# The last row tiles of a slab in a four-layer graph kernel: where the splits of h stand, which engine converts, and what is split ahead

### Which function is being tuned?

```python
h = relu(layernorm(x));  x = x + (adj/rowsum) @ h @ W_in + (adj.T/colsum) @ h @ W_out
h = relu(layernorm(x));  x = x + (adj.T @ h) * (1/colsum)[:, None]
h = relu(layernorm(x));  x = x + concat([h, adj @ h], axis=1) @ W2
h = relu(layernorm(x));  y = silu((adj @ h) @ W3 + b);  x = x + silu((adj @ y) @ W3 + b)
```

### Which lines change?

In every slab the `hi` of the last four transposed tiles goes ACT for q = 29 and 30 and DVE for q = 28 and 31; before it was 29 and 31 on ACT in the first three slabs, and 29, 30 and 31 in the last. In the last slab the two halves of an h split move from the end of tile u = 1 to tile u = 2, behind the natural `hi` and `lo` of tile u = 3. The `lo` of the next pass's first tile is issued on DVE in tile q = 31, ahead of that tile's own conversion, and ACT's waits for the first four tiles of that pass become finer.

```diff
         def hi_on_act(q, last):
+            if q >= SLOTS - 4:
+                return q in (SLOTS - 3, SLOTS - 2)
             return q % 4 != 0 if last else q % 2 == 1
...
(ACT, slab)
                         natural_hi(J, q + 1, first)
+                    if last and u == 2 and q // 4 >= 3:
+                        split_group(1, q // 4 - 3)
...
-                    if last and u == 1 and q // 4 >= 3:
-                        split_group(1, q // 4 - 3)
...
(ACT, chunk)
-                        if k == 0:
-                            act.wait_ge(nat_used, SL * SLOTS)
-                        if k == 2:
-                            act.wait_ge(t_used, SL * SLOTS)
+                        if k < 2:
+                            act.wait_ge(nat_used, SL * SLOTS - 1 + k)
+                        else:
+                            act.wait_ge(t_used, SL * SLOTS - 3 + k)
...
(DVE, slab)
                         natural_lo(J, q + 1)
+                    if last and u == 2 and I >= 3:
+                        split_group(1, I - 3)
+                    if last and q == SLOTS - 1:
+                        chunk_lo(0, 0)
...
-                    if last and u == 1 and I >= 3:
-                        split_group(1, I - 3)
...
+            def chunk_lo(oc, k):
+                dve.wait_ge(a_hi, oc * T + k + 1)
+                dve.tensor_tensor(lo_at(PLACES1[k]), tile1(oc, k), f32(hi_at(PLACES1[k])),
+                                  ALU.subtract).then_inc(a_lo, 1)
...
(DVE, chunk)
-                    dve.wait_ge(a_hi, oc * T + k + 1)
-                    dve.tensor_tensor(lo_at(PLACES1[k]), tile1(oc, k), f32(hi_at(PLACES1[k])),
-                                      ALU.subtract).then_inc(a_lo, 1)
+                    if not (lead and k == 0):
+                        chunk_lo(oc, k)
```

### What did one profiled run look like?

The page is one execution under the profiler, slowest core; times in us unless marked ns, Lnnn a source line. Parts: engine busy times, 40 slices in busy tenths (PEclk is TensorE's granted clock), DMA queues, the critical chain, the costliest instruction groups (busy, mean ns, idle before and its releaser), DMA issues.

```text
span 1248.7 us, 16403 instructions
## 1 busy us (share of the span) xinstructions
PE 1231.1 (99%) x6124; PEld 1026.7 (82%) x6124; DVE 978.7 (78%) x1262; ACT 891.4 (71%) x1474; POOL 131.7 (11%) x164
## 2 busy tenths in 40 slices
PE   8999999999999999999999999999999999999998
PEld 7888888888888887778888888888887888888886
DVE  7998777787777888998989989565647954549887
ACT  5777777777777887888888787565537844458774
POOL 2000000000000322202222222020101000000000
PEclk9999999999999999999999999999999999999999
DMA  9777777878887988899889999675657975768794
GB/s 308 286 292 286 284 275 270 294 267 285 298 300 280 333 290 304 315 359 346 319 327 347 342 350 352 244 286 204 244 192 245 358 254 214 265 247 303 292 385 165
DMA packets 116687, 362.17 MB, mean 290 GB/s; under 512 B 5760, under 2 KB 12672, under 8 KB 116608
## 3 DMA queue, kind: packets, MB, share of 16 engines
q1 hardware_dynamic: 112384, 359.03, 79.0%
q10 hardware_dynamic: 4224, 2.10, 0.6%
HBM read 291.90 MB, written 69.21 MB: 289 GB/s over the span
## 4 chain that ended last, share of the span: by engine, by line
PE 87%; DVE 6%; ACT 3%; POOL 1%; issue 1%; DMA 1%; SPq 0%; ACTq 0%; DVEq 0%; POOLq 0%
PE psP L1156 22%; PE psT L1156 11%; PE psP L1158 11%; PE psT L1205 8%; PE psQ L1156 7%; PE psT L1158 5%; PE psQ L1130 5%; PE psQ L1132 4%; PE psQ L1131 4%; PE psQ L1158 3%; PE psE L1167 3%; DVE lo L1071 1%; DVE lo L919 1%; DVE lo L1042 1%; ACT hi L621 1%
## 5 line engine op out<-in xcount | busy, mean ns | idle before, releaser
L1071 DVE TENSOR_TENSOR lo<-raw,hi 128x1024 fp32r<-128x1024 f32 x231 | 278.3, 1231 | 102.3 <-ACT hi L725 101.8
L725 ACT ACTIVATE hi<-raw 128x1024 fp32r<-128x1024 f32 x231 | 241.0, 1057 | 125.6 <-PE psP L1158 69.4
L919 DVE TENSOR_TENSOR lo<-stage,hi 128x1024 fp32r<-128x1024 f32 x128 | 156.2, 1221 | 69.0 <-ACT hi L621 68.1
L1156 PE MATMUL psP<-hi,h_hi 128*128 128x512 f32 x496 | 166.2, 416 | 4.2 <-DVE lo L850 4.0
L850 DVE TENSOR_TENSOR lo<-raw,hi 128x1024 fp32r<-128x1024 f32 x128 | 155.8, 1217 | 3.7 <-ACT hi L586 3.7
L613 ACT ACTIVATE stage<-psT 128x512 f32<-128x512 f32 x256 | 148.9, 587 | 10.4 <-PE psT L1205 10.1
L1156 PE MATMUL psP<-lo,h_hi 128*128 128x512 f32 x496 | 154.5, 393 | 0.0
L1158 PE MATMUL psP<-hi,h_lo 128*128 128x512 f32 x496 | 153.5, 391 | 0.0
L621 ACT ACTIVATE hi<-stage 128x1024 fp32r<-128x1024 f32 x72 | 76.2, 1058 | 99.6 <-PE psQ L1132 99.3
L586 ACT ACTIVATE hi<-raw 128x1024 fp32r<-128x1024 f32 x128 | 134.3, 1049 | 6.5 <-DMA raw<-in_adj_dram 3.6
L1042 DVE TENSOR_TENSOR lo<-raw,hi 128x1024 fp32r<-128x1024 f32 x104 | 124.9, 1232 | 11.6 <-ACT hi L693 11.1
(11 more groups left out here) (203 smaller groups left out, 2024.8 us busy)
## 6 DMA issues: line engine op xcount, KB each, us to landing
raw<-adjT_scratch SPq DMA_DIRECT2D x144, 1024.0 KB, 5.0
raw<-in_adj_dram SPq DMA_DIRECT2D x122, 1024.0 KB, 7.4
adjT_scratch<-stage SPq DMA_DIRECT2D x64, 1024.0 KB, 5.2
keep<-in_adj_dram SPq DMA_DIRECT2D x4, 1024.0 KB, 11.8
keep<-adjT_scratch SPq DMA_DIRECT2D x3, 1024.0 KB, 4.9
raw<-in_adj_dram SPq DMA_DIRECT2D x4, 512.0 KB, 6.5
out_dram<-x ACTq DMA_DIRECT2D x8, 256.0 KB, 4.3
acc<-adjT_scratch SPq DMA_DIRECT2D x1, 1024.0 KB, 6.9
```

The lines of the kernel that those rows point to most:

```text
L725: act.activation(hi_at(place2(n)), tile2(n), ACT.Copy).then_inc(a_hi, 1)
L919: dve.tensor_tensor(lo_t, t_dst(q), f32(hi_t), ALU.subtract).then_inc(t_lo, 1)
L1071: dve.tensor_tensor(lo_at(place2(n)), tile2(n), f32(hi_at(place2(n))), ALU.subtract).then_inc(a_lo, 1)
L1156: pe.matmul(dst[:, b, :], wh, m[:, half[b]], start=opens, stop=False)
```

### How long did it take before?

| | |
|---|---|
| median of 3 runs | 1251.53 us (1251.39 to 1255.62) |
| profiled execution, its own time | 1250.52 us |
| its span | 1248.7 us |
| PE busy | 1231.1 us (99%) |
| DVE busy | 978.7 us (78%) |
| ACT busy | 891.4 us (71%) |
| mean granted TensorE clock | 0.998 of full speed |
| PE busy, 480 to 500 us | 19.40 of 20 us |
| PE busy, 500 to 520 us | 19.39 of 20 us |
| DVE busy, 500 to 520 us | 19.85 of 20 us |
| ACT, `hi` of a transposed tile (line 621) | 1058 ns |
| DVE, the same (line 886), 400 to 500 us | 694 ns |

### What happened to the run time?

About level: a run takes 0.28% less time than it did.

Over 12 runs of each kernel, taken together, the changed kernel took 1251.53 us (1247.27 to 1253.39) and the kernel before 1254.41 us (1248.13 to 1256.69). The ratio is 0.9972, with a 95% interval from 0.9959 to 0.9985: 3.5 us faster, between 1.9 and 5.1 us. The span of the profiled execution is 1245.4 us (1247.27 us its own time), against 1248.7 us.

The account below looks back on a forecast made before the run. TensorE was taken as the bound, busy for 1231.1 of 1248.7 us, so only its waits could be won back: 2.0 + 0.9 = 2.9 us off 1251.5 gives 1248.6 us, 8 times in 10 between 1246.0 and 1252.5 us.

Parts of the forecast that it names:

- the order of the h splits: Last slab: h_lo no longer ahead of the next row tile's lo, ending five TensorE waits; 2.0 us back.
- the slab ends: First three slabs' ends: VectorE converts the last transposed tile sooner, ending TensorE's 0.2 us waits; 0.7 us back in all.
- the end of the last slab: Last transposed tile's lo sooner, next pass's first lo using idle VectorE time; TensorE's 0.2 us wait taken back.
- the other side: Moved h_lo and chunk lo make TensorE wait instead: about 1.7 us more, 1253.2 us; slower by over 0.5%: 0.03.
- Its other half: Last slab: h_lo delays the transposed tile's lo at u = 2 by 0.68 us in five row tiles.
- The second tile of the next pass: Second tile of chunk 0: TensorE's 0.6 us wait stays, its lo behind the addition to acc; no gain.

### Why was the prediction right, and where it was mis-sized?

**What sets the time.** The forecast took TensorE as the bound and counted only waits of TensorE as gain: 2.9 us, within 0.5% of before. The kernel came out faster by 3.5 us (1.9 to 5.1), within 0.5%, and the same order of instructions on one chip with nearly equal starts showed 3.9 us. The forecast time of 1248.6 us starts from 1251.5 us, the median of three runs of the kernel before; over 12 runs that kernel takes 1254.41 us, and the changed one 1251.53 us. Direction and size were right as a whole. Inside the sum the misses partly cancel, and that part is luck: the order of the h splits brought 1.1 us more than its term, the slab ends 0.7 us more, and the end of the last slab 0.6 us less, with the wrong sign.

**The order of the h splits.** An h split makes the `hi` and `lo` halves of h for the next pass. A slab is 32 tiles of the matrix, numbered 0 to 31; a row tile is four tiles of the matrix (u = 0 to 3), and a natural lo is the `lo` of a tile as it is read, not transposed. The forecast said: in the last slab the lo half of the h split (0.68 us on VectorE) stands ahead of the next row tile's natural lo, makes it 0.4 us late for TensorE five times, and moving it brings back 2.0 us. This is the main cause of the measured outcome: with this part alone the kernel's ratio was 0.997 (0.9957 to 0.9983), and TensorE gained 3.0 us at those five places. The mechanism was right and the term was mis-sized: 3.1 us in the whole change, 0.6 us and not 0.4 us each. The 0.4 us came from the view of waits, which begins the idle time at the modelled end of the work before. The timeline from start to start gives the full price. TensorE at the fifth row tile, the kernel before and then the changed kernel on the same chip (start, duration, operation):

```profile
488.14 1.09 PE L1205 MATMUL psT<-ident,raw 128*128 128x128 f32 x8
489.63 0.50 PE L1130 MATMUL psP<-hi,h_hi 128*128 128x512 f32 x1 [0.40 <-DVE lo L850]
```

```profile
484.44 1.07 PE L1214 MATMUL psT<-ident,raw 128*128 128x128 f32 x8
485.31 0.50 PE L1139 MATMUL psP<-hi,h_hi 128*128 128x512 f32 x1
```

From the eight transposes to the first product it is 489.63 - 488.14 = 1.49 us before and 485.31 - 484.44 = 0.87 us after, a difference of 0.62 us where the row says 0.40. The transposes are said to last 1.07 to 1.09 us, but the next matmul follows 0.87 us after their start when nothing holds it: about 0.2 us of the wait hides under a modelled end.

**The slab ends.** The forecast took back 0.7 us at the first three slabs' ends, since VectorE converts the last transposed tile in 694 ns where ScalarE took 1058 ns, so that its lo comes sooner. No other part of the change acts there. The waits are gone, and the lead grew by 0.31 to 0.34 us at each end and by 0.15 us more two tiles later, 1.4 us in all: too small for the same reason, 0.2 us listed against a third of a microsecond from start to start. The later 0.15 us were not in the forecast.

**The end of the last slab: the step that missed.** The forecast also gave 0.2 us back there, as the next pass's first lo would use idle time of VectorE. TensorE lost 0.38 us instead; the wait rose from 0.2 to 0.6 us. The step that failed is the overlap of that lo with idle time of VectorE, and two things stand in its place. The idle time (0.50 us ahead of the cast that makes the `hi` of transposed tile 31, seen with that lo put back) is shorter than the lo (1.23 us), so the cast began 0.7 us later. And the removed wait for tile 31's natural lo brings TensorE to that cast 0.6 us sooner. With the h splits left as before, the same moved lo did no harm to speak of, and TensorE gained 0.22 us there. With the lo put back behind the slab, the wait was gone and TensorE gained 0.35 us. So the fear that this lo would make TensorE wait, which the forecast had named as a part of the other side, came true: it was given 1.2 us, and the place of the lo cost 0.7 us, from a gain of 0.35 us to a loss of 0.38 us. Its other half, that h_lo at u = 2 would delay the transposed tile, did not: no such wait is in the changed kernel's trace.

**The second tile of the next pass.** The forecast said that TensorE's 0.6 us wait there would stay, because the lo of that tile stands behind an addition that waits for the slab's last product. It stayed at 0.6 us.

**Why the two profiles differ by 3.3 us all the same.** That number is a sum of chances and the change. By 40 us the changed kernel's trace led by 2.3 us; three of four further traces of the unmodified kernel led by then too (2.1, 2.5 and 2.6 us), so this is not the change's. Near 670 us it lost 3.4 us to a wait for normalised rows, behind a slow GpSimd operation, that the unmodified kernel shows too, in two traces of five; on one chip both kernels had it. With the 4.6 us of the slabs and the 0.4 us lost at the end of the last one, 2.3 + 4.6 - 0.4 - 3.4 = 3.1 us, about the 3.3 us of the spans. Of these the change's part is 4.6 - 0.4 = 4.2 us; 3.9 us in the pair of traces with the same start and the same waits.

### What carries over to other kernels?

Where one engine is bound and another feeds it in order, put side work behind the statement that the bound engine asks for next, not ahead of it: moving the 0.68 us h_lo past one lo was worth 0.6 us each time. Price a wait from start to start of the bound engine's work around it, in two traces, since the idle time in a row begins at a modelled end. And before a piece is moved into another engine's idle time, compare its length with that idle time as it will be once the other waits are gone.

### What did the runs show of the hardware?

**Four-element operations of GpSimd that take microseconds.** The norm factors of a row tile are four small operations of GpSimd. The timeline of GpSimd, the kernel before without the waits (span 1246.1 us), then with them (span 1252.7 us):

```profile
665.25 1.12 POOL L501 TENSOR_SCALAR var_eps<-meanvar 128x4 f32<-128x4 f32 x1 [24.44 <-DVE meanvar L791]
666.45 0.52 POOL L502 TENSOR_SCALAR minus_mean<-meanvar 128x4 f32<-128x4 f32 x1
666.93 1.98 POOL L504 TENSOR_TENSOR rstd<-var_eps,minus_half 128x4 f32<-128x4 f32 x1
669.05 0.42 POOL L507 TENSOR_TENSOR shift<-minus_mean,rstd 128x4 f32<-128x4 f32 x1
669.56 1.09 POOL L501 TENSOR_SCALAR var_eps<-meanvar 128x4 f32<-128x4 f32 x1
670.72 1.05 POOL L502 TENSOR_SCALAR minus_mean<-meanvar 128x4 f32<-128x4 f32 x1
```

```profile
665.35 2.85 POOL L501 TENSOR_SCALAR var_eps<-meanvar 128x4 f32<-128x4 f32 x1 [24.45 <-DVE meanvar L791]
668.28 3.59 POOL L502 TENSOR_SCALAR minus_mean<-meanvar 128x4 f32<-128x4 f32 x1
671.84 1.03 POOL L504 TENSOR_TENSOR rstd<-var_eps,minus_half 128x4 f32<-128x4 f32 x1
673.01 0.20 POOL L507 TENSOR_TENSOR shift<-minus_mean,rstd 128x4 f32<-128x4 f32 x1
...
673.61 0.23 POOL L502 TENSOR_SCALAR minus_mean<-meanvar 128x4 f32<-128x4 f32 x1
```

and VectorE, first beside the first, then beside the second:

```profile
668.23 3.45 DVE L1042 TENSOR_TENSOR lo<-raw,hi 128x1024 fp32r<-128x1024 f32 x3
```

```profile
668.32 3.46 DVE L1042 TENSOR_TENSOR lo<-raw,hi 128x1024 fp32r<-128x1024 f32 x3
```

The same operation on 128x4 elements took 0.23, 0.52 or 3.59 us. The long one covers three lo operations of VectorE, back to back, and ends 0.09 us behind them. Near 714 us it took 5.86 us in this trace and 1.31 us in the clean one. ScalarE's normalisation waits for the result, and TensorE for that. Spans on GpSimd are rough, but `shift` ends 3.7 us later in the second, and the wait of TensorE answers to that. VectorE's own rows up to that place agree between the two to 0.1 us, the whole difference of their starts. The first trace had the same three lo operations, and there three GpSimd operations got through beside them, `shift`, `var_eps` and `minus_mean` (0.42, 1.09 and 1.05 us). They end at 669.47, 670.65 and 671.77 us, each within 0.1 us behind one of the three, which end at 669.41, 670.55 and 671.68 us. A third place is between 520 and 528 us: `var_eps` took 2.25 us in the kernel with the h splits moved alone and in the one with the next pass's first lo put back, 1.10 to 1.12 us in the nine other traces, and the longer one cost TensorE 0.8 us. What decides which of the two courses an execution takes stayed open. At the two places of the second pass, traces that were taken together on one chip agreed with each other (four, two and three of them); at the third place, two of those four differed from the other two.

The Trainium skill, page "SBUF — State Buffer", section "Who interferes with whom", says that a VectorE instruction with two SBUF inputs contends with a GpSimd instruction that reads SBUF. The traces agree in this: the lo operations read two SBUF operands, and beside them a GpSimd operation that took 0.23 us elsewhere lasted 3.59 us and ended just behind the third. That contention is the cause is argued from these ends; no run took the lo operations away.

**What such a wait costs beyond itself.** The busy times by stretch of the changed kernel's first trace (us of the stretch, then busy us and instructions of PE, PEld, DVE, ACT and POOL, the granted clock, the DMA share and GB/s):

```profile
665.00:670.00 5.00, 3.31 (x15) 2.30 (x13) 2.51 (x3) 1.02 (x3) 4.69 (x6) 1.00 1.01 372
670.00:672.00 2.00, 1.32 (x6) 1.15 (x7) 0.69 (x1) 2.00 (x4) 0.77 (x2) 0.79 1.02 416
672.00:674.00 2.00, 2.00 (x6) 1.54 (x5) 1.87 (x2) 2.00 (x5) 0.00 (x0) 0.50 0.07 27
674.00:676.00 2.00, 2.00 (x11) 1.60 (x11) 0.93 (x2) 2.00 (x4) 0.00 (x0) 0.85 0.29 20
```

After TensorE had been idle for 2.4 us the granted clock was 0.50, the 1.2 GHz level, from 672 to 674 us, and 6 matmuls ran there; pairs of 128x512 products followed each other at 0.86 us (672.02 to 672.88 us), and at 0.47 us in the next stretch, where the clock was 0.85 on average (674.58 to 675.05 us). So the wait of 2.4 us cost 3.4 us from start to start. Two such waits, 3.3 us each from start to start, make nearly all of the 6.6 us between the spans 1246.1 and 1252.7 us of one and the same kernel, more than the whole change brings; a gain of 4 us could be priced only in traces with the same waits.
